# Preparing batch 1 of the attention inside the first unit of maxima

## What was changed

Batch 1 leaves the functions that stand ahead of the pipeline. `prepared(-1)` and `valued(0)` now give batch 1, so its statistics, rows, transposes and projections of q and k run in steps 0 to 26 of unit -1, and its projection of v in steps 0 to 4 of unit 0. Its rows are now made by ScalarE (act_rows) in place of VectorE, its parts go to the buffers that the other batches use in place of two of its own, and the stack of unit 2 is loaded by sp_unit(0) in place of sp_first.

```diff
--- before.py
+++ after.py
@@ -108,8 +108,6 @@
         xn_p = flat[:, 0:TPB * DX].rearrange("p (i d) -> p i d", d=DX)
         pad_rows = probs[:, PSLOTS - 1, 0:DX]
         probs_flat = probs[:].rearrange("p r s -> p (r s)")
-        part_first = [probs_flat[:, n * 4 * S:(n + 1) * 4 * S].rearrange("p (n s) -> p n s", n=4).bitcast(F32R)
-                      for n in range(2)]
         xn0 = [probs_flat[:, n * TPB * DX:(n + 1) * TPB * DX].rearrange("p (i d) -> p i d", d=DX) for n in range(4)]
 
         osb_flat = osb[:].rearrange("p n s -> p (n s)")
@@ -696,15 +694,15 @@
             return U % 3
 
         def parts_of(b, c):
-            return part_first[c] if b == 1 else (part, part2)[c]
+            return (part, part2)[c]
 
         def prepared(U):
             b = (U + 3) // 2
-            return b if U % 2 and 2 <= b < B else None
+            return b if U % 2 and 1 <= b < B else None
 
         def valued(U):
             b = (U + 2) // 2
-            return b if U % 2 == 0 and 2 <= b < B else None
+            return b if U % 2 == 0 and 1 <= b < B else None
 
         def projected(U):
             return (U - 2) // 2 if U % 2 == 0 and U >= 2 else None
@@ -749,8 +747,8 @@
 
         def act_hi(eng, b, c, n, bank):
             eng.wait_ge(s_qk, 4 * b + 2 * c + n + 1)
-            if n == 0 and b >= 2:
-                eng.wait_ge(s_part, STORES * (2 * (b - 1) + c + 1 if b > 2 else c + 1))
+            if n == 0 and b >= 1:
+                eng.wait_ge(s_part, STORES * (2 * (b - 1) + c + 1))
             nc.scalar.activation(parts_of(b, c)[:, 2 * n, :], ps[:, bank, :], ACT.Identity, bias=bcol[:, c, n:n + 1]
                                  ).then_inc(s_hi, 1)
 
@@ -950,78 +948,50 @@
             eng.wait_ge(s_x2, 2 * b + j + 1)
 
 
-        FIRST_QK = ((2, 3, 4, 5), (3, 4, 5, 7))
-        FIRST_T = ((0, 1), (1, 2))
-        FIRST_V = ((7, 0), (0, 1))
+        FIRST_QK, FIRST_T, FIRST_V = (3, 4, 5, 7), (0, 1), (0, 1)
 
         def sp_first(eng):
             sp_parts(eng, 0, 0)
             stack_q(eng, 0, 0)
             sp_parts(eng, 0, 1)
             sp_stack(eng, 0, 1)
+
+        def pe_first(eng):
+            pe_norm(eng, npr, 0, xn_n, banks=FIRST_T)
+            eng.wait_ge(npr.ev0, 1)
+            eng.wait_ge(npr.ev1, 1)
             for c in range(2):
-                sp_parts(eng, 1, c)
-            sp_stack(eng, 1, 0)
-
-        def pe_first(eng):
-            for b in range(2):
-                eng.wait_ge(npr.xn, TPB * b + TPB)
-                if b:
-                    eng.wait_ge(s_lo, 1)
-                for c in range(DC):
-                    for i in range(TPB):
-                        mm = nc.tensor.transpose(ps[:, FIRST_T[b][c], i * P:(i + 1) * P], xn_n[:, i, c * P:(c + 1) * P],
-                                                 ident[:])
-                    mm.then_inc(npr.tp, 1)
-                eng.wait_ge(npr.ev0, b + 1)
-                eng.wait_ge(npr.ev1, b + 1)
-                for c in range(2):
-                    for n in range(2):
-                        if b and c + n < 2:
-                            eng.wait_ge(s_lo, 2 * c + n + 2)
-                        elif b:
-                            eng.wait_ge(s_vs, 1)
-                        for k in range(DC):
-                            pe_qk(eng, c, n, k, FIRST_QK[b][2 * c + n])
-                if b:
-                    eng.wait_ge(s_vs, 2)
-                for i in range(TPB):
-                    pe_v(eng, i, FIRST_V[b][i // 2])
-
-            eng.wait_ge(s_lo, 8)
-            eng.wait_ge(s_vs, 4)
+                for n in range(2):
+                    for k in range(DC):
+                        pe_qk(eng, c, n, k, FIRST_QK[2 * c + n])
+            for i in range(TPB):
+                pe_v(eng, i, FIRST_V[i // 2])
+            eng.wait_ge(s_lo, 4)
+            eng.wait_ge(s_vs, 2)
 
         def act_first(eng):
-            for b in range(2):
-                if b:
-                    eng.wait_ge(s_v, 2)
-                for c in range(DC):
-                    act_norm_chunk(eng, npr, b, c, FIRST_T[b][c])
-                for c in range(2):
-                    for n in range(2):
-                        act_hi(eng, b, c, n, FIRST_QK[b][2 * c + n])
-                if b == 0:
-                    eng.wait_ge(s_part, STORES)
-                    stack_k(eng, 0, 0)
+            for c in range(DC):
+                act_norm_chunk(eng, npr, 0, c, FIRST_T[c])
+            for c in range(2):
+                for n in range(2):
+                    act_hi(eng, 0, c, n, FIRST_QK[2 * c + n])
+            eng.wait_ge(s_part, STORES)
+            stack_k(eng, 0, 0)
 
         def dve_first(eng):
-            for b in range(2):
-                eng.wait_ge(s_x1[xbuf(b)], 16)
-                dve_stats(eng, npr, b)
-                dve_rows(eng, npr, b, xn_n, (lambda: eng.wait_ge(npr.tp, 2)) if b else None)
-            for b in range(2):
-                for c in range(2):
-                    for n in range(2):
-                        dve_lo(eng, b, c, n, FIRST_QK[b][2 * c + n])
-                for half in range(2):
-                    dve_v(eng, b, half, FIRST_V[b][half])
+            eng.wait_ge(s_x1[0], 16)
+            dve_stats(eng, npr, 0)
+            dve_rows(eng, npr, 0, xn_n)
+            for c in range(2):
+                for n in range(2):
+                    dve_lo(eng, 0, c, n, FIRST_QK[2 * c + n])
+            for half in range(2):
+                dve_v(eng, 0, half, FIRST_V[half])
 
         def pool_first(eng):
-            for b in range(2):
-                pool_norm(eng, npr, b)
-            eng.wait_ge(s_lo, 8)
-            for b in range(2):
-                pool_bias(eng, b)
+            pool_norm(eng, npr, 0)
+            eng.wait_ge(s_lo, 4)
+            pool_bias(eng, 0)
 
 
         A_BANK, T_BANK = 3, 7
@@ -1051,11 +1021,15 @@
                             eng.wait_ge(s_at, 2 * U - 1)
                         elif rt is not None:
                             eng.wait_ge(r1.d, NSTEP * rt + 1)
+                        else:
+                            eng.wait_ge(s_vs, 4)
                         pe_heads(eng, 2 * U - 1, A_BANK)
                 if scored and s == (26 if U % 2 else 22):
                     if U % 2 == 0:
                         if pj is not None:
                             eng.wait_ge(s_x2, 2 * pj + 1)
+                        else:
+                            eng.wait_ge(s_vs, 2 * vv + 2)
                         pe_heads(eng, 2 * U, T_BANK)
                     else:
                         if pr is not None:
@@ -1066,7 +1040,10 @@
 
                 if vv is not None:
                     if s == 0:
-                        eng.wait_ge(s_at, 2 * U - 1)
+                        if U:
+                            eng.wait_ge(s_at, 2 * U - 1)
+                        else:
+                            eng.wait_ge(s_lo, 4 * vv + 3)
                         pe_v(eng, 0, A_BANK)
                     if s == 1:
                         pe_v(eng, 1, A_BANK)
@@ -1100,10 +1077,12 @@
                     pe_ranks(eng, r1, rt)
                 if pr is not None:
                     if s == 11:
-                        eng.wait_ge(s_at, 2 * U)
+                        if U >= 1:
+                            eng.wait_ge(s_at, 2 * U)
                         pe_norm(eng, npr, pr, xn_n, chunks=(0,), banks=(A_BANK, T_BANK))
                     if s == 12:
-                        eng.wait_ge(s_at, 2 * U - 1)
+                        if U >= 1:
+                            eng.wait_ge(s_at, 2 * U - 1)
                         if rt is not None:
                             eng.wait_ge(r1.slot, NSLOT * rt + 6)
                         pe_norm(eng, npr, pr, xn_n, chunks=(1,), banks=(A_BANK, T_BANK))
@@ -1125,8 +1104,6 @@
             pr, pj, rt = prepared(U), projected(U), routed(U)
             for s in range(32):
                 if scored:
-                    if U == 0 and s == 0:
-                        eng.wait_ge(s_part, 4 * STORES)
                     act_exp(eng, U, s)
                 if U >= 1 and s == 4:
                     act_heads(eng, 2 * U - 1)
@@ -1251,7 +1228,7 @@
 
         def sp_unit(eng, U):
             pr, pj = prepared(U), projected(U)
-            if 1 <= U and U + 2 < NU:
+            if 0 <= U and U + 2 < NU:
                 sp_stack(eng, (U + 2) // 2, U % 2)
             if pr is not None:
                 for c in range(2):
```

## The computation

```python
def attention(x):                     # 16 heads of 16, bias, softmax over 512 keys
    qkv = einsum('bse,ef->bsf', x, W_qkv) + b_qkv          # split per head in q, k, v
    a = softmax(einsum('bqhd,bkhd->bhqk', q, k) / sqrt(16))
    return einsum('bse,ef->bsf', a @ v, W_out) + b_out

def ffn(x):                           # 8 experts, hidden 512, top 2 of softmax(x @ Wg)
    h = relu(einsum('nd,edf->enf', xt, W1))
    return einsum('ne,end->nd', combine, einsum('enf,efd->end', h, W2))

x = x + 0.5 * ffn(layernorm(x))
x = x + attention(layernorm(x))
x = x + 0.5 * ffn(layernorm(x))
```

## Where the time went without the edit

| what | value |
|---|---|
| profiled execution | 1416.5 us, its span 1414.7 us |
| TensorE busy over the span | 1259.7 us, 89% |
| VectorE, ScalarE, GpSimd busy | 54%, 37%, 29% |
| mean granted TensorE clock | 0.966 of full speed |
| 430 to 440 us: TensorE busy, granted clock | 1.94 us of 10, 0.50 |
| 500 to 510 us (unit 0): TensorE busy, granted clock | 10.00 us of 10, 1.00 |
| VectorE's low part of q or k, L760 | 751 ns each |
| VectorE's statistics of a row tile, L294 | 412 ns each |
| VectorE's aggregate of a row tile, L301 | 156 ns each |
| ScalarE's high part of q or k, L754 | 688 ns each |

### One profiled run, no edit

One profiled execution on the slowest core, in us unless ns is written; L12 is line 12 of the kernel. 1 busy time (PEld: TensorE's weight loads), 2 busy tenths in 40 slices (PEclk: granted clock), 3 DMA queues, 4 the chain that ended last, 5 costly groups with the idle time before them and its releaser, 6 DMA issues.

```text
span 1414.7 us, 22863 instructions
## 1 busy us (share of the span) xinstructions
PE 1259.7 (89%) x5748; PEld 795.2 (56%) x5749; DVE 763.6 (54%) x2220; ACT 525.1 (37%) x1005; POOL 410.1 (29%) x328
## 2 busy tenths in 40 slices
PE   4545999999995999999999999999984699999997
PEld 4543766766663445555554555455433466766665
DVE  6672333333333876777767777778614333333333
ACT  3001222222211175665656565657651122222221
POOL 2776333333331100020303030302021333333333
PEclk9999999999997799999999999999987799999999
DMA  9833444344335845443435344543022334344343
GB/s 328 290 111 101 65 64 65 65 63 67 64 45 102 179 71 106 76 129 69 119 69 129 70 127 76 111 95 79 20 70 79 86 64 67 64 64 66 63 65 41
DMA packets 105526, 130.32 MB, mean 92 GB/s; under 512 B 16368, under 2 KB 78320, under 8 KB 105200
## 3 DMA queue, kind: packets, MB, share of 16 engines
q1 hardware_dynamic: 75968, 90.92, 27.1%
q0 software_dynamic: 27456, 36.46, 15.6%
q10 hardware_dynamic: 2032, 2.12, 0.9%
HBM read 67.45 MB, written 63.87 MB: 93 GB/s over the span
## 4 chain that ended last, share of the span: by engine, by line
PE 74%; DVE 8%; ACT 5%; issue 5%; POOL 5%; DMA 1%; ACTq 1%; SPq 0%; DVEq 0%; POOLq 0%
PE ps L587 18%; PE ps L605 17%; PE ps L873 7%; PE ps L837 7%; PE ps L893 6%; PE ps L596 4%; POOL xs_lists L457 4%; PE ps L738 4%; DVE mx L862 4%; PE ps L578 2%; ACT probs L880 2%; PE ps L939 2%; PE ps L745 2%; PE ps L360 2%; ACT w2s L724 1%
## 5 line engine op out<-in xcount | busy, mean ns | idle before, releaser
L862 DVE TENSOR_REDUCE mx<-ps 128x1 f32<-128x512 f32 x512 | 333.0, 683 | 130.1 <-PE ps L837 128.5
L880 ACT ACTIVATE probs<-ps 128x512 f32<-128x512 f32 x512 | 293.6, 602 | 209.0 <-PE ps L873 202.3
L587 PE MATMUL ps<-w1s,xT 128*128 x576 | 275.7, 602 | 0.3 <-issue 0.3
L605 PE MATMUL ps<-w2s,osb 128*128 x1152 | 272.2, 379 | 0.0
L837 PE MATMUL ps<-kst,qst 128*128 128x512 f32 x512 | 255.3, 509 | 9.0 <-DVE mx L862 5.7
L873 PE MATMUL ps<-qst,kst 128*128 128x512 f32 x512 | 217.3, 427 | 7.1 <-ACT probs L880 6.4
L605 PEld LDWEIGHTS ps<-w2s,osb 128*128 128x128 f32 x1152 | 207.8, 190 | 22.4
L632 DVE COPY osb<-ps 128x512 f32<-128x512 f32 x144 | 99.6, 692 | 212.1 <-PE ps L596 212.1
L673 POOL DMA_INDIRECT out<-attn,tidx x72 | 111.9, 1554 | 194.3 <-DMA out<-attn,tidx 177.6
L673 POOL DMA_INDIRECT x_after_ffn<-attn,tidx x72 | 111.5, 1548 | 183.7 <-DMA x_after_ffn<-attn,tidx 172.7
L618 ACT COPY xT<-ps 128x256 f32<-128x256 f32 x144 | 53.6, 372 | 290.9 <-PE ps L578 290.7
(11 more groups left out here) (150 smaller groups left out, 1065.0 us busy)
## 6 DMA issues: line engine op xcount, KB each, us to landing
parts<-xs_lists SPq DMA_DIRECT2D x144, 130.0 KB, 2.1
qst<-qk_parts SPq DMA_DIRECT2D x96, 128.0 KB, 4.1
kst<-qk_parts SPq DMA_DIRECT2D x90, 128.0 KB, 5.4
qk_parts<-parts SPq DMA_DIRECT2D x28, 256.0 KB
qk_parts<-w2s SPq DMA_DIRECT2D x28, 256.0 KB
w2s<-in_L_ffn_W SPq DMA_DIRECT2D x13, 512.0 KB, 8.3
x<-in_L_attn_X SPq DMA_DIRECT2D x8, 512.0 KB, 5.1
w1s<-in_L_ffn_W SPq DMA_DIRECT2D x8, 512.0 KB, 8.1
```

What stands on the lines that cost most here:

```text
L587: mm = nc.tensor.matmul(ps[:, 2 + w, :], xsT[:, w, c * P:(c + 1) * P], w1s[:, ds(e, 1), c:c + 1, :].rearrange("p a b f -> p (a b f)"), sta ...
L605: mm = nc.tensor.matmul(ps[:, 6 + w, 0:D], hidT[:, w, c * P:(c + 1) * P], w2s[:, ds(e, 1), c:c + 1, :].rearrange("p a b f -> p (a b f)"), ...
L862: nc.vector.tensor_reduce(mx[:, U % 2, col:col + 1], ps[:, max_bank(U, s), :], AXX, ALU.max).then_inc(s_red, 1)
L880: nc.scalar.activation(probs[:, (32 * U + s) % PSLOTS, :], ps[:, 4 + s % 2, :], ACT.Exp, scale=LOGIT_SCALE).then_inc(s_exp, 1)
```

## Timing with the edit

The kernel now needs 0.74% more time.

The changed kernel takes 1427.16 us (median of 6 runs, 1425.59 to 1429.76), against 1416.04 us for the kernel before: 1.0074 times as long, 95% interval 1.0053 to 1.0096, or 11.1 us more by the medians. The ratios and intervals are those on record for each set of runs; the quotient of two medians can lie up to 0.001 beside them. Its profiled execution took 1426.15 us, with a span of 1424.4 us. In a second set of runs it took 1425.79 us against 1416.30 us, with 1.0075 as the ratio (1.0055 to 1.0094). Of the kernel with extra matmuls, further down, one execution took 2430.96 us at a lower granted clock (0.862) and is left out of its median.

A forecast was written before the change was run, and what follows sets the result against it. Two limits on unit 0's maxima: TensorE on batch 1 until 465 us and the stack landing at about 465.5 us. Added work 12.2 us, clock 3 us, less 1.5 and 0.5 us, gave 13 us slower: 1429.5 us, range 1421 to 1438.

The forecast's parts named there:

- The start of the maxima: First maxima of unit 0: taking batch 1's projections away starts them at most 0.5 us earlier, since the stack lands at 465.5 us.
- Statistics of batch 1 in unit -1: Steps 0 to 7 of unit -1: statistics and aggregates on the already full VectorE add 2.4 us.
- Transposes, projections and low part in unit -1: Steps 11 to 24 of unit -1: TensorE's work adds 5.5 us; step 26's low part adds 0.7 us.
- The clock in unit -1: TensorE idles before unit -1's maxima, so projections begin at clock 0.50 and cost some 3 us more until it rises.
- v in unit 0: Unit 0, where TensorE has no gap: batch 1's projection of v adds 3.6 us.
- a better clock: Unit 0 starts at the full clock and gets about 1.5 us back.
- The sum: Whole kernel: all terms, with the 0.5 us at the start, make it 13 us slower.
- The strongest alternative named: Stack lands well before 465 us and unit -1 holds clock 1.00: about 1417 us; chance of within 0.5% 0.14.

## Looking back

### Why the prediction was right on the direction and the size, and what its terms had wrong

**Main cause.** The change took batch 1's preparation, 10.7 us of projections on TensorE above all, from a place where it cost nothing and put it where most of it is paid. Ahead of the pipeline, batch 1's projections ran while unit 0's stack of q and k was on its way from DRAM; TensorE finished them at 465 us, and the stack's last DMA, issued at 453.8 us and 11.1 us under way, landed at about 464.9 us. Without them TensorE stood idle for 11.78 us and the first maximum started at 465.75 us, where it had started at 465.88. From the first maximum to the end of unit 0's scores the kernel then took 61.7 us in two traces, where it had taken 51.1 us. That the wait is what swallowed the gain is shown by a run: with 8 of the 14 loads of that stack left out, the changed kernel started its maxima at 456.5 us and took 1418.12 us in place of 1427.16, while the kernel before, with the same loads left out, still started them at 466.9 us.

**The start of the maxima: the mechanism right, the size too small.** The prediction had at most 0.5 us to win there, because two limits end together and the chain of waits names only the later one. It took the stack's landing to be 465.5 us, counted from the end of the last issue; counted from its start it is 464.9 us, 1.0 us before the first maximum. The gain was 0.1 us in one trace, in which the stack was issued 1.2 us later, 1.2 us in a second trace and 0.9 us with v alone moved. The time of issue moves by about a microsecond from trace to trace in unchanged code too: with the short stack the kernel before issued it 1.0 us later, since batch 0's projections got the full clock later.

**Statistics of batch 1 in unit -1, predicted 2.4 us: a little too small.** With statistics and rows alone put back ahead of the pipeline, unit -1 was 3.1 us shorter. The kernel was 2.7 us faster, which is not clear of the noise between the two sets of runs. The sum counted VectorE's own instructions. It left out the chain from the aggregate over GpSimd and ScalarE to the transposes, which the steps of unit -1, 0.6 us each, are too short to hide: VectorE stood for 1.41 us before it.

**Transposes, projections and low part in unit -1, predicted 6.2 us: near, in part by luck.** With statistics and rows out of the way, unit -1 was still 5.0 us longer than before (25.4 against 20.4 us). The prediction added up TensorE's work and put a maximum at 0.43 us. That is its time on the chain at a clock of 0.50; at 1.00, where the clock stood beside the projections, it was 0.23 us. The first line is from unit 0 of the kernel before (clock 0.50), the second from the changed kernel (clock 1.00):

```profile
491.42 0.43 PE ps L837
```

```profile
485.15 0.23 PE ps L835
```

By these two numbers its 14 maxima were 2.8 us too dear, an estimate. Other things made up for it: VectorE made three low parts of q and k (0.74 us each) before the row of maxima where the prediction counted one, it waited 1.6 us for TensorE, and the transposes ran at 0.50.

**The clock in unit -1, predicted to cost 3 us: the term that was sized wrong.** That idling would lower the clock was right: the windows have it at 0.50 from 458 us until about 483 us. The prediction then had the projections begin at 0.50 and pay 3 us. In one trace the clock rose just before them, at 1.00 from 484 us, and they paid nothing. In the other it rose at about 485.6 us, the first projections ran at 0.50, and unit -1 was 1.4 us longer (29.9 against 28.5 us). Until then the lower clock cost little, because VectorE's pace sets the maxima: in the kernel before they came 0.61 us apart at 1.00, and at 0.50 as well (19 in 11.55 us):

```profile
474.40 11.55 PE ps L837 x19
```

Filling the wait with 10.5 us of matmuls whose results nobody reads kept the clock at 1.00 up to the first maximum. It changed the 61.7 us above by 0.3 us and left the ratio to the kernel before where it was (1.0075 and 1.0075). The Trainium skill says of loop structure (TensorE: Matmul & The Clock Gate, "Loop structure matters more than you think") that a long wait for a DMA makes the matmuls behind it run cold. The trace agrees for the clock, 0.50 when the maxima began, and the run with the filled wait shows that the clock at that point is worth about 0.3 us here.

**v in unit 0, predicted 3.6 us, less 1.5 us for a better clock: right within the spread.** That is 2.1 us net. Unit 0 was 2.6 us longer than before in one trace of the changed kernel and 1.5 us in the other, and 1.6 us with v alone moved (3.4 us in that kernel's median time, with 0.9 to 5.4 us as the interval). The clock makes the difference. Before, unit 0 ran at 0.50 for its first 4.3 us. Where it starts at 1.00 with v in it, it takes 27.9 to 28.0 us, in three traces; where it starts at 0.50 and gets the full clock about 2.3 us later, 29.0 us, in three others. Half of 4.3 us is 2.1 us, so at an equal clock v costs about 3.6 us (27.9 less 26.4, and 2.1), an estimate from these traces. That unit 0 starts at the full clock held in one trace of the changed kernel and not in the other; what decides it is not known.

**The sum.** Predicted 13 us more, measured 11.1 us (7.5 to 13.6 us by the interval). In the first trace statistics 3.1, transposes and projections 5.0 and unit 0 2.6 us make 10.7 us. The 3 us for the clock in unit -1, of which none or 1.4 us appeared, is more than the whole difference; the statistics, put too low, and the projections, put too high, nearly cancel.

**The other side.** The strongest alternative named was about 1417 us, if the stack came well before 465 us and the clock held. The changed kernel with the short stack took 1418.12 us, within its interval the same as the kernel before; so the alternative was sized well, and what it asked for, an early stack, is what this kernel does not have. The clock did not hold there either: it was at 0.50 when the maxima began, and at 1.00 from 476 us.

### What to carry to other kernels

When work stands ahead of a pipeline, look for every transfer that the pipeline's first instruction waits for, and take issue plus time to landing: a wait that ends 1.0 us before another is on no chain, and still holds the gain to 1.0 us. Work beside such a transfer was free here, and in the fill of the pipeline, whose steps are short because only one engine sets their pace, it cost 8.1 to 9.5 us. Whether the change can pay with a faster transfer is open. With the transfer short in both kernels the moved preparation was 4.0 us faster, 1418.12 against 1422.07 us, but the kernel before with its whole transfer took 1416.46 us, and the short one leaves loads out.

Trace a kernel twice before its stages are read to a microsecond: the two traces here put more than 1 us in different stages and agree on the whole.

### What the runs showed of the hardware

- The stack moves slowly. Each of its loads fills 16 partitions. The window of 458 to 462 us in the trace of before, where only such loads and stores behind them are under way, has the DMA engines fully busy at a third of the rate that the stores of 128 partitions reach later (up to 407 GB/s in slices of 474 to 500 us):

```profile
458.00:462.00 4.00, 4.00 (x12) 2.03 (x11) 1.50 (x2) 1.74 (x3) 0.00 (x0) 1.00 1.10 123
```

  The 12 loads of 128 KB are 1.57 MB, and 1.57 MB at 123 GB/s is 12.8 us, most of the 15.4 us from the first issue at 449.46 us to landing. The Trainium skill (SBUF — State Buffer, "Door 1: The DMA port swizzle") measures 104 GB/s for a transfer to partitions 0 to 15 and puts it down to the few ports that they reach. The trace is near it with 123 GB/s, over loads that go to six such groups in turn. That the partitions are the reason here is not shown, since no run varied them, and the windows of 490 to 498 us, with the loads of a later stack under way, have 167 to 184 GB/s.
- In the changed kernel a DMA of 8 KB behind such loads on SyncE's queue took 11.1 us to land, where the loads took 8.7 us in the median. The same size on ScalarE's queue landed in 2.0 us there, beside stores at 330 GB/s, but in 6.2 us in the kernel before with the short stack, where SyncE's queue had a stack in flow. The Trainium skill (DMA: Bandwidth & Descriptors, "Queues, rings and completion order") says that both queues end in the same 16 DMA engines, which take them in turn by packets. The traces agree: another queue spares the small transfer the line, not the traffic of a stack.
- Shortening one transfer made the kernel before 5.6 us slower. It moved the queue's later transfers 8 us ahead, onto a small one that is on the critical path; 2.7 us of the 5.6 are shown to be that.
- TensorE's clock fell to 0.50 within 3 us of the end of 10.5 us of full work (matmuls until 465.02 us, 0.73 in the window of 467 to 468 us, 0.50 in the next), and after 8.5 us at VectorE's pace in the kernel before. The same idling does not always lower it as soon: in the two traces of the changed kernel the last matmul ended at 454.0 and 453.0 us, and the clock fell in the microsecond of 456 us (0.66) and in that of 458 us (0.64).
